# Order of loads, exponents, value bias and key context in the prologue of a gated cross-attention and expert kernel

**Trace summary.** How to read it: one execution, slowest core, us unless ns; L and a number is a source line. 1 busy time by engine, 2 the same in 40 slices (tenths; PEclk the granted TensorE clock), 3 DMA queues, 4 the chain that set the end, 5 groups by cost and what they waited for, 6 DMA issues and landing times.

```text
span 287.2 us, 7381 instructions
## 1 busy us (share of the span) xinstructions
PE 273.7 (95%) x2379; PEld 238.6 (83%) x2379; DVE 208.7 (73%) x681; ACT 166.4 (58%) x444; POOL 139.4 (49%) x259
## 2 busy tenths in 40 slices
PE   7799999999999999999999989999999999999993
PEld 3558898888898888998779979999878789988992
DVE  3578579999999999898887986696554726534554
ACT  3243466777767777767577555786436545543551
POOL 2417245577877777544688532544302342222331
PEclk9799999999999999999999999999999999999998
DMA  6999998110101554456132221511212102210122
GB/s 143 273 286 371 375 372 305 38 39 38 39 37 41 184 185 184 148 185 184 75 103 89 92 79 58 130 59 53 67 41 59 51 24 60 91 54 27 54 62 60
DMA packets 19851, 34.58 MB, mean 120 GB/s; under 512 B 2518, under 2 KB 14612, under 8 KB 19801
## 3 DMA queue, kind: packets, MB, share of 16 engines
q1 hardware_dynamic: 15513, 21.28, 22.9%
q0 software_dynamic: 4144, 12.62, 14.2%
q10 hardware_dynamic: 144, 0.07, 0.1%
HBM read 27.60 MB, written 6.75 MB: 120 GB/s over the span
## 4 chain that ended last, share of the span: by engine, by line
PE 79%; DVE 10%; issue 4%; ACT 3%; DMA 2%; POOL 1%; SPq 1%; ACTq 1%; DVEq 0%; POOLq 0%
PE pS L1822 19%; PE pB L1598 11%; PE pB L1892 11%; PE pT L1508 6%; PE pB L1618 6%; PE pB L1897 5%; PE pA L1508 4%; PE pS L1552 3%; PE pA L1531 2%; PE pT L1531 2%; DMA W1s<-in_L_xattn_wq_dram 2%; DVE mx L896 2%; PE pT L1628 2%; DVE Pb L904 1%; PE pT L1867 1%
## 5 line engine op out<-in xcount | busy, mean ns | idle before, releaser
L1822 PE MATMUL pS<-znf,W1c 128*128 128x128 f32 x576 | 71.2, 277 | 0.4 <-issue 0.4
L1822 PEld LDWEIGHTS pS<-znf,W1c 128*128 128x128 f32 x576 | 67.1, 192 | 3.7 <-issue 3.0
L452 POOL DMA_INDIRECT out_dram<-yo,idxs x17 | 17.3, 1020 | 72.0 <-DVE yo L1302 68.6
L1598 PEld LDWEIGHTS pB<-VB,PT 128*128 128x128 f32 (+1 forms) x320 | 38.1, 192 | 3.0 <-issue 3.0
L1598 PE MATMUL pB<-VB,PT 128*128 128x51 f32 (+1 forms) x320 | 39.5, 272 | 0.7 <-DVE xs L926 0.2
L737 ACT ACTIVATE hA<-pS,b1s 128x128 f32<-128x128 f32 x72 | 20.5, 368 | 33.6 <-PE pS L1822 32.4
L1892 PE MATMUL pB<-W2p,hT 128*128 128x512 f32 x136 | 38.9, 407 | 0.2 <-DVE ticks L1311 0.2
L1271 DVE TENSOR_SCALAR hA<-pS,b1s 128x128 f32<-128x128 f32 x72 | 20.2, 343 | 19.8 <-PE pS L1822 16.4
L599 ACT ACTIVATE Pb<-Pb 128x616 f32<-128x616 f32 x32 | 22.9, 717 | 18.9 <-DVE Pb L904 18.7
L748 ACT ACTIVATE hT<-hA 128x512 fp32r<-128x512 f32 x36 | 23.0, 642 | 12.7 <-DVE hA L1271 12.6
L435 POOL DMA_INDIRECT zin<-rows_dram,idxg x21 | 23.2, 1104 | 12.8 <-issue 5.3
(11 more groups left out here) (274 smaller groups left out, 535.0 us busy)
## 6 DMA issues: line engine op xcount, KB each, us to landing
W1s<-in_L_ffn_W_dram SPq DMA_DIRECT2D x8, 1024.0 KB, 10.1
W2s<-in_L_ffn_W_dram SPq DMA_DIRECT2D x8, 1024.0 KB, 11.3
rows_dram<-pay POOLq DMA_DIRECT2D x16, 260.0 KB, 2.4
xs<-in_x_dram SPq DMA_DIRECT2D x3, 512.0 KB, 7.5
W2s<-in_sel_dram SPq DMA_DIRECT2D x1, 385.0 KB
zin<-rows_dram,idxg POOLq DMA_INDIRECT x21, 3.7
out_dram<-yo,idxs POOLq DMA_INDIRECT x17
W1s<-in_L_xattn_wk_dram SPq DMA_DIRECT2D x1, 256.0 KB, 3.1
```

The costliest lines, as they stand in the source:

```text
L1598: t = e.matmul(pB[:, 17 * h0:17 * h0 + 51], PT[i % 2][0:n, c, :], VB[0:n, b, c, :], start=(c == 0), stop=(c == NC - 1), skip_group_check=True)
L1822: t = e.matmul(pS[:, 2 * (s % 2) + n, 128 * c:128 * c + 128], W1c[k][n][:, 128 * c:128 * c + 128], znf[s % 2][:, 128 * k:128 * k + 128], s ...
```

**Timings so far.**

| | before |
|---|---|
| median of 3 runs | 289.72 us |
| profiled execution, its own time / its span | 289.0 us / 287.2 us |
| mean granted TensorE clock | 0.991 |
| PE / DVE / ACT / POOL busy | 273.7 / 208.7 / 166.4 / 139.4 us |
| shares of the chain that ended last | PE 79%, DVE 10%, issue 4%, ACT 3%, DMA 2%, POOL 1% |
| value bias broadcast, 128.0 KB: issue to landing | 5.8 us |
| constants but the identity, 185.5 KB: issue to landing | 6.0 us |
| wv, 256.0 KB: issue to landing | 6.6 us |

**Reference program.**

```python
def layernorm(x): return (x - mean(x)) / sqrt(var(x) + 1e-5)
# x [2,1024,256], ctx [2,77,256], mask [2,77] (True hides a key), 16 heads of 16
Q = layernorm(x) @ wq.T + bq
K = ctx @ wk.T + bk
V = ctx @ wv.T + bv
scores = where(causal | mask, -inf, Q K^T / 4)      # causal: key index > query index
P = softmax(scores)        # 1/77 everywhere if all scores are -inf
x = x + tanh(g_xattn) * ((P V) @ wo.T + bo)
xt = layernorm(x)
p = softmax(xt @ Wr + br); e = argmax(p)            # one expert per token
y = relu((layernorm(xt) * ln_g + ln_b) @ W1[e] + b1[e]) @ W2[e] + b2[e]
x = x + tanh(g_ffn) * y * max(p)
```

**Modification.** The two exponent columns leave the constants and become two memsets of GpSimd. The mask load moves from SyncE's queue to ScalarE's; wv is loaded ahead of the constants. The value bias is loaded as one row and added by a third matmul on a row of ones in each batch's accumulation; GpSimd's multiplications by the valid column and VectorE's addition go. VectorE makes the four pieces of K's context ahead of the first normalised x, and TensorE transposes that x between the two halves of K, with three warm-up matmuls in front where two and two stood.

```diff
-    ("pcol", 1), ("p32", 1), ("t1", NT), ("mhalf", 1), ("mone", 1),
+    ("pcol", 1), ("p32", 1), ("t1", NT),
...
+        powers = sb("powers", [128, 2])
...
-        bvb = stage("W1", D)
+        bvr = stage("W1", D, 1)
+        one_row = stage("W1", 128, 1)
...
-        mhalf, mone = cv("mhalf"), cv("mone")
+        mhalf, mone = powers[:, 0:1], powers[:, 1:2]
...
@@ SyncE @@
             load_w("wk")
-            e.dma_start(maskr[:, :], mask.rearrange("b k -> (b k)").partition_broadcast(128)).then_inc(d["mr"], 16)
             load_x(0, 1)
             load_w("wq")
+            load_w("wv")
             e.dma_start(cst[:, 128:CONST_W], consts[:, 128:CONST_W]).then_inc(d["cst"], 16)
             load_x(1, 2)
-            load_w("wv")
...
@@ GpSimd @@
-            e.dma_start(bvb, bv.partition_broadcast(128)).then_inc(d["bv"], 16)
-            e.wait_ge(d["cst"], 16)
+            e.dma_start(bvr, bv.rearrange("(o d) -> o d", o=1)).then_inc(d["bv"], 16)
+            e.memset(powers[:, 0:1], -0.5).then_inc(g["pool_own"], 1)
+            own.up()
+            e.memset(powers[:, 1:2], -1.0).then_inc(g["pool_own"], 1)
+            e.wait_ge(g["pool_own"], own.up())
             rstd1(0)
...
-            e.wait_ge(d["bv"], 16)
             e.wait_ge(g["dve_vcol"], 1)
             for b in range(B):
-                e.tensor_scalar(bvv[:, b, :], bvb[0:LK, :], vcol[0:LK, b:b + 1], None, ALU.mult).then_inc(
-                    g["pool_V"], 1)
...
+                    e.wait_ge(d["cst"], 16)
                     e.tensor_copy(iotab[:, :], cv("iota128")).then_inc(g["pool_iota"], 1)
...
@@ ScalarE @@
             e.dma_start(ident, consts[:, 0:128]).then_inc(d["id"], 16)
+            e.dma_start(maskr[:, :], mask.rearrange("b k -> (b k)").partition_broadcast(128)).then_inc(d["mr"], 16)
...
@@ VectorE @@
             e.memset(onesb[:, :], 1.0).then_inc(g["dve_ones"], 1)
+            e.memset(one_row, 1.0).then_inc(g["dve_one_row"], 1)
...
-            normed1(0)
             e.wait_ge(g["dve_own"], t_mean)
             for k in range(2):
                 for b in range(B):
                     e.scalar_tensor_tensor(out=CV[:, k, b, :], in0=KI[:, b, :],
                                            scalar=cmean[:, 2 * k + b:2 * k + b + 1], in1=CV[:, k, b, :],
                                            op0=ALU.mult, op1=ALU.add).then_inc(g["dve_ck"], 1)
+            normed1(0)
...
-                    e.wait_ge(g["pool_V"], 4)
+                    e.wait_ge(g["pool_V"], 2)
                     for b in range(B):
-                        e.scalar_tensor_tensor(
-                            out=vnat[:, b, :, 0:16], in0=pB[0:LK, 256 * b:256 * b + 256].rearrange(
-                                "p (h d) -> p h d", h=H), scalar=vcol[0:LK, b:b + 1],
-                            in1=bvv[:, b, :].rearrange("p (h d) -> p h d", h=H), op0=ALU.mult,
-                            op1=ALU.add).then_inc(g["dve_V"], 1)
+                        e.tensor_scalar(
+                            vnat[:, b, :, 0:16], pB[0:LK, 256 * b:256 * b + 256].rearrange("p (h d) -> p h d", h=H),
+                            vcol[0:LK, b:b + 1], None, ALU.mult).then_inc(g["dve_V"], 1)
...
@@ TensorE @@
             weight("wq", "T1")
-            warm(2, pS[:, 3, :])
-            e.wait_ge(g["dve_CV"], 1)
-            transpose_x(0)
-            warm(2, pS[:, 3, :])
+            warm(3, pS[:, 3, :])
             e.wait_ge(g["act_wT"], 1)
             e.wait_ge(g["dve_ck"], 4)
             for m in range(2):
...
                 t.then_inc(g["pe_K"], 1)
+                if m == 0:
+                    transpose_x(0)
...
+                    e.wait_ge(g["dve_one_row"], 1)
+                    e.wait_ge(d["bv"], 16)
                     for b in range(B):
                         for k in range(2):
-                            t = e.matmul(pB[0:LK, 256 * b:256 * b + 256], ctxT[:, k, LK * b:LK * b + LK],
-                                         wT["wv"][:, k, :], start=(k == 0), stop=(k == 1))
+                            e.matmul(pB[0:LK, 256 * b:256 * b + 256], ctxT[:, k, LK * b:LK * b + LK],
+                                     wT["wv"][:, k, :], start=(k == 0), stop=False)
+                        t = e.matmul(pB[0:LK, 256 * b:256 * b + 256], one_row[:, 0:LK], bvr, start=False, stop=True)
```

More of the change, by code:

```diff
@@ L176, in flamingo @@
         brow2 = W2s[0:6, 5 * 2048 + F + D:5 * 2048 + F + D + 128]
-        bvv = W1s[0:LK, 5 * 2048:5 * 2048 + B * D].rearrange("p (b d) -> p b d", b=B)
         def cv(name):
@@ L200, in flamingo @@
             "act_z", "act_sz", "act_ge", "act_R0", "act_zn", "act_W1", "act_W2h", "act_h", "act_hT",
-            "dve_own", "dve_ones", "dve_bst", "dve_valid", "dve_CV", "dve_ck", "dve_bcol", "dve_vcol", "dve_mv1",
+            "dve_own", "dve_ones", "dve_one_row", "dve_bst", "dve_valid", "dve_CV", "dve_ck", "dve_bcol", "dve_vcol", "dve_mv1",
             "dve_xh", "dve_Kbd", "dve_bias0", "dve_Sm", "dve_V", "dve_VB", "dve_pois", "dve_On", "dve_x2", "dve_mv2",
@@ L2014, in constants @@
     put("t1", 128 * np.arange(NT)[None, :])
-    put("mhalf", -0.5)
-    put("mone", -1)
     return c, sel
```

**Estimate beforehand.** TensorE was taken to wait on loads and small results in the first 16 us and be busy from about 27 us; gains of 0.7 and 0.5 us less 0.4 us gave 0.8 us net, predicting 288.8 us, range 287.4 to 290.3.

**Effect.** Faster: a run takes 0.66% less time than it did.

| | before | changed |
|---|---|---|
| median | 290.26 us (20 runs, 288.03 to 294.36) | 288.16 us (20 runs, 286.55 to 290.40) |
| ratio to before, 95% interval | | 0.9934 (0.9912 to 0.9955), about 1.9 us less |
| profiled execution, its own time / its span | 289.0 / 287.2 us | 286.55 / 284.7 us |
| mean granted TensorE clock | 0.991 | 0.993 |
| VectorE / ScalarE / GpSimd busy | 208.7 / 166.4 / 139.4 us | 208.6 / 165.7 / 137.5 us |

A forecast was written before the change was run, and what follows sets the result against it.

The forecast's parts named there:

- its own sum, 0.8 us: Whole kernel: net gain of 0.8 us, from 1.2 us gained up to K against about 0.4 us for the bias row.
- the two terms of the gain: Ahead of K on TensorE: 0.7 us for wq landing earlier and 0.5 us for a warm-up gone for good.
- wq lands 0.6 to 0.9 us earlier: Opening loads: mask off the queue and value bias as one row bring wq earlier; entered in the sum as 0.7 us.
- One warm-up less, 0.5 us: TensorE between wq's transposes and K: three warm-ups instead of four and x's transposes, one of about 0.5 us gone for good.
- the sum of 1.2 us up to K: TensorE's opening up to K: 0.7 us for wq plus 0.5 us for the warm-up.
- The mask's issue, 0.46 us of SyncE's queue: Opening chain of waits: issuing the mask load takes 0.46 us; the change takes it off that queue, helping wq land earlier.
- The bias row costs 0.9 us, of which 0.4 us comes through: Value matmuls, first tile: 12 instructions instead of 8, about 0.9 us more; TensorE's slack hides all but about 0.4 us.
- No later wait on the constants: After K on TensorE: the constants, now loaded behind wv, should be there when K is done; no later wait expected.
- The strongest way to the other side: Opening: fewer warm-ups delay TensorE's full clock, late wv or constants hold the first scores; costs 2 us, giving 290.9 us.
- Carried to the end: From about 27 us: TensorE is busy to the end and should carry the net gain of 0.8 us through.

**Why the prediction was right, and what it missed.**

The forecast was 288.8 us, 0.9 us less than the 289.72 us known then; its own sum, 0.8 us, gives 288.9. The kernel took 288.16 us, and the ratio 0.9934 stands for 1.9 us less. Direction and range held; half the size was missing, and of the two terms of the gain one was too small and the other nearly nothing.

**The main cause.** TensorE comes earlier to wq's transposes, and with them to everything behind: they start at 7.71 us instead of 8.76 us, the first scores at 14.34 us instead of 15.54 us, and the third tile's at 32.40 us instead of 33.35 us, 0.95 us that nothing later took back. The time from wq's transposes to the first scores hardly depends on the kernel: 6.78 us before, 6.63 us changed, 6.52 us with the loads and exponents alone, 6.67 us with the engines' order and the bias row alone, 6.69 us with the mask put back, 6.85 us with the old bias put back, 6.91 us with the kernel before and more warm-ups. So what counted is when wq's transposes can start.

The rest of the 1.9 us is argued, not shown. Most likely it is the runs in which the kernel before was much slower: in 11 of 25 further runs its mean granted clock was 0.981 or 0.982, with a median of 290.17 us against 288.27 us for the other 14. A second trace of the unchanged kernel, taken in such a run (290.66 us), shows the first scores at 17.25 us: the clock fell to the 1.2 GHz level, TensorE waited 0.82 us for the first normalised x, and K's matmuls took 2.26 us instead of 1.26 us; a second low stretch from 26.1 to 29.4 us cost 1.3 us more. Of 20 runs of the changed kernel one was of that kind, and of all 55 runs of kernels with the change or parts of it two, against 16 of 38 of the kernel before. If 11 of 25 runs lose 1.9 us, that is about 0.8 us on average, an estimate; with the 0.95 us it comes near the 1.9 us measured. It can't be pressed further: the median of the kernel before itself moved by 0.6 us between its two sets of runs (290.26 us of 20, 289.66 us of 25).

**wq lands 0.6 to 0.9 us earlier: right in direction, mis-sized and partly hidden.** It landed 1.9 us earlier (6.85 instead of 8.71 us). TensorE could use 1.05 us of it, where 0.7 us was in the sum, as it now waits first for wk (1.54 us) and bk (0.29 us).

**One warm-up less, 0.5 us: it brought next to nothing.** A warm-up at the lower clock does cost 0.43 us (three took 1.28 us in the chain). But the stretch at the lower clock stayed 3.3 us long, and K's first half moved into it: it took 1.02 us there, the second half, at the full clock, 0.53 us. From wq's transposes to the query the kernel before took 4.37 us and the changed one 4.14 us; the kernel with only the loads and exponents changed, which keeps the four warm-ups, took 4.11 us. That the sum of 1.2 us up to K met the 1.2 us seen at the first scores is therefore luck: 1.05 us came from wq and 0.15 us from the rest, where 0.7 and 0.5 us were forecast.

**Loads or bias row?** The forecast lumped them, and the runs show that they overlap. With only the order of loads, the mask's queue and the exponents changed, the first scores came at 14.26 us and the ratio was 0.9940; with only the engines' order and the bias row, at 14.31 us and 0.9900. In the second it was the load of the row that did it, as wq landed 1.1 us earlier there. Where the mask stayed on SyncE's queue, wq took 6.1, 5.7 and 6.0 us to land with the bias broadcast to 128 partitions (128 KB) and 5.0 and 4.5 us with the row (1 KB), about 1.2 us less. Where the mask was moved it is not so plain: 5.8 and 4.7 us with the broadcast, 4.7 us with the row. What else in the order of loads gave the 4.7 us was not separated.

**The mask's issue, 0.46 us of SyncE's queue, was taken off the path as a gain: half wrong.** That frees SyncE's queue (wq is issued at 2.15 instead of 2.62 us), but on ScalarE's queue the mask is issued at 1.15 us, ahead of wk at 1.21 us. wk took 4.4 to 4.7 us to land in the three kernels that have this, against 2.9 to 3.2 us in the five traces with the mask behind wk, and bk, whose landing is now on the chain, took 4.7 to 4.8 us against 3.5 to 4.1 us. The changed kernel with the mask alone put back started its first scores at 13.91 us and took 286.58 us in 5 runs (0.9899, interval 0.9831 to 0.9967). So the move very likely cost time; the forecast did not ask what the mask would now go ahead of.

**The bias row costs 0.9 us, of which 0.4 us comes through: both mis-sized.** From the start of the value matmuls to the instruction behind them TensorE took 3.14 us instead of 1.73 us, 1.4 us more. From the first to the third scores it was only 0.25 us more: 18.06 us in the changed kernel, against 17.81 us in the kernel before and in the changed one with the old bias. TensorE's slack in the first tile swallowed the rest, as forecast.

**No later wait on the constants: right.** None of the longer waits of TensorE in the changed kernel, from K to the first scores, is on them; the 0.28 us ahead of the first scores is on ScalarE's copy of wv, as before. The forecast put no price on the exponents, since GpSimd's wait was not on the chain of the trace that it had; in the second trace of the kernel before TensorE did wait 0.82 us for the first normalised x.

**The strongest way to the other side did not come.** It had TensorE's full clock return later with fewer warm-ups. In the trace it returned earlier, at 10.8 us instead of 12.0 us, after a low stretch of the same 3.3 us. The forecast was right to look at the clock, and wrong to read one trace as the state of before: judging by the one run of the slow kind that was traced, the risk that it gave to the changed kernel was being paid by the kernel before in 11 of 25 runs. The Trainium skill, page "TensorE: Matmul & The Clock Gate", Part 1, says that the same kernel shows a different number of slow matmuls from run to run, depending on where in the gate's period the kernel starts. These runs agree that it differs: in two traces of one program the low stretch ahead of the first scores was 3.3 and 6.7 us long, and the first scores came at 15.54 and 17.25 us.

**Carried to the end: right.** From the first scores of the third tile to those of the last, 96.82 us before and 96.85 us after. The further 1.4 us between the two first traces, at the 64 small matmuls of the last ids, is no gain of the change: in a second trace of the kernel before those matmuls ran in 0.87 us without a gap.

**What stays open.** In the runs with a mean granted clock of 0.992 or more the changed kernel is about 0.4 us faster by the medians (287.87 us of 16 against 288.25 us of 13) and 0.8 us by the means; so few runs cannot tell this from the 0.95 us that the traces show. The changed kernel's only trace was its fastest run, and no trace of a usual run was taken. The two kernels with the mask behind wk and the bias row, at 286.54 and 286.58 us, are 1.6 us faster than the changed one (1.0 us by the ratios), more than the 0.03 and 0.43 us that they gain on it at the first scores; the rest has no cause in these traces. Why the runs at 0.981 or 0.982 became rarer with either half of the change is open too.

**What to carry to other kernels.**

Before a prologue is tuned from one trace, look at how the times and the mean granted clock of its runs spread: here one program gave 15.54 and 17.25 us for the same point, and 1.9 us between two groups of runs. A small load moved to another queue goes ahead of something; look at what it overtakes, since 19.2 KB of mask held 256 KB of wk up by about 1.5 us. Two shortcuts to the same point do not add: each brought 1.2 us to the first scores, and both together as much. Work taken out of a stretch at the lower clock saves little if useful work moves in: K's first half took 1.02 us in the place of a warm-up of 0.43 us and the transposes of x.

**What the runs showed of the hardware.**

- A row broadcast to 128 partitions by a load can hold another load up even where nobody waits for it: with 128 KB in place of 1 KB wq took 5.7 to 6.1 us to land instead of 4.5 to 5.0 us in five traces with the mask on SyncE's queue, and 5.8 instead of 4.7 us with the bias alone put back in the changed kernel. One trace with the broadcast, that of the loads and exponents alone, had 4.7 us all the same.
- The granted clock in the profile's rows can be wrong. In the changed kernel with the old bias it reads 1.00 in the stretch

```profile
5.50:12.00 6.50, 6.19 (x24) 4.65 (x25) 4.17 (x21) 1.19 (x2) 3.54 (x8) 1.00 1.05 267
```

  but the timeline of that trace has

```profile
5.81 1.11 PE L1513 MATMUL pT<-cst,W1s 128*128 128x128 f32 x4 [1.36 <-DMA W1s<-in_L_xattn_wk_dram]
...
9.04 1.49 PE L1508 MATMUL pS<-onesb 128*128 128x512 bf16 x3
```

  where the same four transposes take 0.66 us at the full clock. The durations decide. The same holds at the start of all eight traces: the rows read 1.00, but the first six warm-ups of 512 columns take 2.74 us, as here in the changed kernel,

```profile
1.06 2.74 PE L1504 MATMUL pS<-onesb 128*128 128x512 bf16 x6 [1.06 <-DVE onesb L1125]
```

  while three take 0.81 us at the full clock. In three traces (the old bias put back, the mask put back, more warm-ups) the slow durations go on without a break to 10 us or later, and the mean granted clock counts none of it. So the groups above, made by that mean, hold runs together whose time at the lower clock differs. The same page of the Trainium skill, Part 1, warns that the clock events of a trace can be unreliable; this trace agrees.
- TensorE sometimes stands idle inside a run of tiny matmuls without any releaser: 0.55 and 0.50 us in one trace of the kernel before, nothing in the seven other traces of this case.
